# Routed attention of a decoder: light windows of all batches first, the heavy attention after, light probabilities normalised on VectorE

**Profile.** How to read it: one execution, slowest core, us unless ns; L and a number is a source line. 1 busy time by engine, 2 the same in 40 slices (tenths; PEclk the granted TensorE clock), 3 DMA queues, 4 the chain that set the end, 5 groups by cost and what they waited for, 6 DMA issues and landing times.

```text
span 2186.2 us, 34242 instructions
## 1 busy us (share of the span) xinstructions
PE 1869.7 (86%) x12130; PEld 1327.5 (61%) x12130; DVE 1158.7 (53%) x3009; ACT 884.8 (40%) x1939; POOL 415.5 (19%) x561
## 2 busy tenths in 40 slices
PE   6976175999999999980999995777999998779998
PEld 5753053686776876760577784665666665247776
DVE  7746764564664655657566558774333333242223
ACT  3434321664664655643344343331222221533443
POOL 3332001341441432430000005540000001100000
PEclk9978565999999999995899997996999999779999
DMA  6200000000000000000000001210000000000000
GB/s 238 92 22 0 0 1 0 1 2 1 2 1 1 2 1 1 1 1 0 1 1 0 0 0 62 74 61 30 15 15 29 14 14 0 1 20 20 19 19 19
DMA packets 11336, 42.82 MB, mean 20 GB/s; under 512 B 3424, under 2 KB 3552, under 8 KB 10720
## 3 DMA queue, kind: packets, MB, share of 16 engines
q1 hardware_dynamic: 11232, 41.44, 5.6%
HBM read 40.39 MB, written 1.05 MB: 19 GB/s over the span
## 4 chain that ended last, share of the span: by engine, by line
PE 71%; issue 11%; DVE 10%; POOL 4%; ACT 3%; DMA 0%; DVEq 0%; POOLq 0%; SPq 0%; ACTq 0%
PE psum L2064 10%; PE psum L1439 7%; PE psum L1393 7%; PE psum L1400 6%; PE psum L2045 5%; PE psum L2047 5%; PE psum L2052 5%; PE psum L1367 3%; PE psum L1736 2%; PE psum L1717 2%; PE psum L622 2%; DVE xn L238 1%; PE psum L1407 1%; PE psum L1448 1%; PE psum L1373 1%
## 5 line engine op out<-in xcount | busy, mean ns | idle before, releaser
L1344 POOL TENSOR_SCALAR work<-work 128x589 f32<-128x589 f32 x256 | 191.2, 761 | 390.5 <-DVE work L1549 390.5
L2064 PEld LDWEIGHTS psum<-work 128*128 128x128 f32 x2048 | 237.5, 192 | 26.8 <-issue 26.8
L1544 DVE TENSOR_SCALAR_CACHE_REDUCE work<-psum 128x589 f32<-128x589 f32 x256 | 190.9, 766 | 111.7 <-PE psum L1393 111.7
L2064 PE MATMUL psum<-work 128*128 128x128 f32 x2048 | 237.7, 275 | 0.0
L1493 ACT ACTIVATE work<-work 128x589 f32<-128x589 f32 x256 | 200.3, 790 | 50.7 <-DVE work L1544 50.2
L2093 ACT ACTIVATE work<-psum 128x512 f32<-128x512 f32 x128 | 76.4, 597 | 247.0 <-PE psum L2047 247.0
L1393 PE MATMUL psum<-work 64*128 64x384 f32 (+1 forms) x1024 | 161.9, 434 | 3.4 <-DVE work L1544 3.4
L2159 DVE TENSOR_TENSOR work<-work,psum 128x512 f32<-128x512 f32 x128 | 88.0, 688 | 133.4 <-ACT work L2093 133.1
L1439 PE MATMUL psum<-work 128*64 128x128 f32 (+1 forms) x2560 | 154.2, 275 | 0.7 <-DVE work L1555 0.4
L1439 PEld LDWEIGHTS psum<-work 128*64 128x64 f32 (+1 forms) x2560 | 138.8, 136 | 17.5 <-issue 16.1
L1400 PE MATMUL psum<-ident,work 128*128 128x128 f32 x1024 | 139.2, 279 | 0.0
(11 more groups left out here) (338 smaller groups left out, 3213.1 us busy)
## 6 DMA issues: line engine op xcount, KB each, us to landing
work<-in_bias_dram SPq DMA_DIRECT2D x32, 616.0 KB, 3.8
work<-in_experts_dram SPq DMA_DIRECT2D x8, 768.0 KB, 4.2
work<-in_experts_dram SPq DMA_DIRECT2D x8, 514.0 KB, 3.6
mats<-in_mats_dram SPq DMA_DIRECT2D x1, 2560.0 KB, 13.3
mats<-in_mats_dram SPq DMA_DIRECT2D x1, 2048.0 KB, 18.1
rows<-in_rows_dram SPq DMA_DIRECT2D x1, 1160.0 KB, 7.8
x<-in_x_dram SPq DMA_DIRECT2D x1, 1024.0 KB, 5.5
out_dram<-x SPq DMA_DIRECT2D x4, 256.0 KB, 2.2
```

Source lines behind the costliest of these rows:

```text
L1344: pool.tensor_scalar(probs, probs, rec_a[:, d % T, j:j + 1], 1.0, ALU.mult, ALU.mult)\
L1544: dve.tensor_scalar(pr_a[:, d % T, j, :], psum[:, scores_at(j)], -1.0, None, ALU.mult, ALU.min, accum_out=nm_a[:, d % T, j:j + 1]).then_in ...
L2064: ins_ = pe.matmul(bank(4 + i % 2)[:, t * P:t * P + P], h_m[:, i % 2, f, t * P:t * P + P], wts[:, e, off + f * P:off + f * P + P], start=( ...
```

**Timings so far.**

| what | value |
|---|---|
| time, median of 3 runs | 2192.34 us (2191.91 to 2196.12) |
| profiled execution, its own time | 2188.01 us |
| its span | 2186.2 us |
| busy over the span: TensorE (PE) | 1869.7 us, 86% |
| VectorE (DVE) | 1158.7 us, 53% |
| ScalarE (ACT) | 884.8 us, 40% |
| GpSimd (POOL) | 415.5 us, 19% |

**Task.**

```python
HEADS, DH = (8, 64);  WIN = 128;  NQ, NKV = (128, 256)      # B = 4 batches, S = 512 tokens, D = 128
def coor_descent(s, k):                                     # 50 rounds over the 512 routing scores
    def body(_, ab):
        a, b = ab
        a = EPS * (logk - logsumexp((s + b) / EPS));  b = -relu(s + a)
        return (a, b)
    ...
def route(x, routing_token, num_tokens):
    scores = coor_descent(einsum('bnd,d->bn', x, routing_token), k)
    return top_k(scores, num_tokens)
def light_local_attn(...):                                  # 4 windows of 128 tokens, 8 heads
    attn = softmax(einsum('bwhid,bwhjd->bwhij', q, k));  out = einsum('bwhij,bwhjd->bwhid', attn, v)
    return out @ wo
def heavy_attn(...):                                        # 128 routed queries, 256 routed keys, 8 heads
    v = v * scores_kv
    attn = softmax(einsum('bhid,bhjd->bhij', q, k));  out = einsum('bhij,bhjd->bhid', attn, v)
    return out @ wo
# x = x + gate * (light + heavy result scattered back to its 128 tokens)
```

**Change tried.** The hardware loop is unrolled and split into two. First all 16 light units run (one window of one batch, all 8 heads), while the projections of the next batch, the descent and the first rankings are placed between them; then the heavy attention of the 4 batches runs, with the gathering and the projections of the next batch between its steps. Heads are taken in pairs, j = 0 and 1 in the lower and the upper 64 partitions. Probabilities are normalised before they are transposed, by VectorE for the light units and by GpSimd for the heavy ones; the product with v is written transposed (v is the stationary operand), so the later transposition of the output is gone. GpSimd also makes the placement matrices.

```diff
-            with pe.Fori(0, B) as b:
-                ...
+            for n in range(NI):
+                item(0, n)
+            for u in range(UL + 3):
+                b, w = divmod(u, T)
+                if u < UL:
+                    scores(u)
+                if u >= 3:
+                    av(u - 3)
+                if 2 <= u < UL + 2:
+                    turn_half(u - 2, 0)
+                if b + 1 < B:
+                    item(b + 1, 3 * w)
+                if 2 <= u < UL + 2:
+                    turn_half(u - 2, 1)
+                if b + 1 < B:
+                    item(b + 1, 3 * w + 1)
+                    item(b + 1, 3 * w + 2)
+                if b >= 1 and w == 2:
+                    light_out(b - 1)
+                ...
+            for b in range(B):
+                more = b + 1 < B
+                heavy_scores(b, 0)
+                heavy_scores(b, 1)
+                if more:
+                    spread(b + 1, 1)
+                    gather(b + 1, 0)
+                heavy_turn(b, 0)
+                if more:
+                    routed_keys(b + 1)
+                heavy_turn(b, 1)
+                if b + 2 < B:
+                    spread(b + 2, 0)
+                heavy_av(b, 0)
+                if more:
+                    routed_values(b + 1)
+                heavy_av(b, 1)
+                if more:
+                    gather(b + 1, 1)
+                    turn_place(b + 1)
+                heavy_out(b)
+                if more:
+                    routed_queries(b + 1)
+                spread_out(b)
...
+            def av(u):
+                ...
+                        ins_ = pe.matmul(bank(5)[DH * j:DH * j + DH, i * P:i * P + P],
+                                         v_l[:, b % 2, w, h * DH:h * DH + DH], pT_l[:, u % 2, j, i * P:i * P + P],
+                                         start=True, stop=True)
...
+            for u in range(UL + 2):
+                ...
+                if u >= 2:
+                    copy_pT(u - 2, 0, u % 2, 4)
+                if u < UL:
+                    probs(u, 0, 2)
+                if u >= 2:
+                    copy_pT(u - 2, 1, u % 2, 4)
+                if more and 3 * w < NQK:
+                    evacuate(b + 1, 3 * w)
+                if u < UL:
+                    probs(u, 2, 5)
+                ...
+                if w == 3 and b < ROUNDS:
+                    descent_log(2 + b, (ROUND - 1) % 2, k_ln[:, 1:2])
+                    if b + 1 < ROUNDS:
+                        descent_exp(3 + b, bias=k_exp[:, 1:2])
...
+            def invert(u):
+                slot, n = (u % 3, HF) if u < UL else ((u - UL) % 2, HF // 2)
+                dve.wait_ge(l_probs, u + 1)
+                if u >= UL:
+                    dve.reciprocal(rec_l[:, slot, 0:n], sums_l[:, slot, 0:n]).then_inc(l_rec, 1)
+                    return
+                step(dve.reciprocal(rec_l[:, slot, 0:n], sums_l[:, slot, 0:n]))
+                probs = pr_l[:, slot, :].rearrange("p (h k) -> p h k", h=n)
+                dve.tensor_tensor(probs, probs, rec_l[:, slot, 0:n].unsqueeze(2).to_broadcast([P, n, P]),
+                                  ALU.mult).then_inc(l_norm, 1)
...
+            PARTS = ((0, 6), (6, 11), (11, 15), (15, 16))
+            EARLY = {12: (0, 0), 13: (0, 0), 14: (0, 1), 15: (0, 1), 16: (1, 0), 17: (1, 0)}
+            for u in range(UL + 3):
+                b, w = divmod(u, T)
+                if 1 <= u <= UL:
+                    invert(u - 1)
+                if u < UL:
+                    max_of(u)
+                if b < ROUNDS and w == 3:
+                    descent_steps(b, *PARTS[w])
+                if u >= 3:
+                    copy_oT(u - 3)
+                if b + 1 < B:
+                    for n in range(max(3 * w, NQK), 3 * w + 3):
+                        evacuate(b + 1, n)
+                if b >= 1 and w == 2:
+                    add_light(b - 1)
+                if b < ROUNDS and w < 3:
+                    descent_steps(b, *PARTS[w])
+                if b < ROUNDS and w == 3:
+                    descent_turn(b)
+                ...
+            for b in range(B):
+                more = b + 1 < B
+                max_of(heavy_unit(b, 0))
+                max_of(heavy_unit(b, 1))
+                if b >= 1:
+                    add_heavy(b - 1)
+                if more:
+                    rank(b + 1, 1, 0)
+                invert(heavy_unit(b, 0))
+                if more:
+                    rank(b + 1, 1, 1)
+                invert(heavy_unit(b, 1))
+                if more:
+                    rank(b + 1, 1, 2)
+                    rank(b + 1, 1, 3)
+                if b + 2 < B:
+                    for t in range(T):
+                        rank(b + 2, 0, t)
+                route_out(b)
...
+            def normalise(u):
+                slot, n = (u - UL) % 2, HF // 2
+                probs = pr_l[:, slot, :].rearrange("p (h k) -> p h k", h=n)
+                pool.wait_ge(l_rec, u + 1 - UL)
+                pool.tensor_tensor(probs, probs, rec_l[:, slot, 0:n].unsqueeze(2).to_broadcast([P, n, HF * P // n]),
+                                   ALU.mult).then_inc(l_norm, 1)
```

More of the change, by code:

```diff
@@ L1604, in flamingo_kernel @@
         NKC = NKV // P
[L1605 to L1609, removed]
+        UL, NPW = B * T, NBF
@@ new lines, in flamingo_kernel @@
+        lw = carve({"q": 2 * NBF * S, "k": 2 * NBF * S, "v": 2 * T * HF * DH, "pr": 3 * HF * P, "pT": 2 * HF * P,
+                    "oT": NBF * S, "placeq": T * NQ, "placek": T * NKV, "nm": 3 * HF, "sums": 3 * HF, "rec": 3 * HF,
+                    "wsk": NKC, "wsq": 2})
+        q_l = lw["q"].rearrange("p (n i q) -> p n i q", n=2, i=NBF)
+        k_l = lw["k"].rearrange("p (n i q) -> p n i q", n=2, i=NBF)
+        v_l = lw["v"].rearrange("p (n t c) -> p n t c", n=2, t=T)
+        pr_l = lw["pr"].rearrange("p (n k) -> p n k", n=3)
@@ L1658, in flamingo_kernel @@
[L1658 to L1665, removed]
-        def route1_pool(pool, step, use, done):
[L1668 to L1677, removed]
+        wsk, wsq = lw["wsk"], lw["wsq"]
@@ new lines, in flamingo_kernel, with item_bank @@
+        LITEMS = [(kind, i) for i in range(NBF) for kind in "qk"] + [("v", i) for i in range(T)]
+        NI, NQK = len(LITEMS), 2 * NBF
+        UPFRONT = [6, 7, 4, 5]
+        def item_bank(b, n):
+            return bank(UPFRONT[n % 4] if b == 0 else 6 + n % 2)
+        l_item, l_qk, l_v = sem("l_item"), sem("l_qk"), sem("l_v")
+        l_scores, l_max, l_probs = sem("l_scores"), sem("l_max"), sem("l_probs")
+        l_rec, l_norm = sem("l_rec"), sem("l_norm")
+        l_turned, l_pT = sem("l_turned"), sem("l_pT")
@@ L1704, in scores @@
[L1704 to L1718, removed]
@@ new lines, in scores @@
+            def scores(u):
+                b, w = divmod(u, T)
+                if w == 0:
+                    pe.wait_ge(l_qk, NQK * (b + 1))
+                if u == 0:
+                    pe.wait_ge(d_exp.sem, d_exp.at(1, 1))
+                if u >= 2:
+                    pe.wait_ge(l_probs, u - 1)
+                for i in range(NBF):
+                    for j in range(2):
+                        at = slice(DH * j, DH * j + DH)
+                        ins_ = pe.matmul(bank(2 * (u % 2) + j)[:, i * P:i * P + P],
+                                         q_l[at, b % 2, i, w * P:w * P + P], k_l[at, b % 2, i, w * P:w * P + P],
+                                         start=True, stop=True)
+                ins_.then_inc(l_scores, 1)
@@ new lines, in turn_half @@
+            def turn_half(u, j):
+                if j == 0:
+                    pe.wait_ge(l_norm, u + 1)
+                    if u == 0:
+                        pe.wait_ge(l_v, T)
+                    if u >= T and u % T == 1:
+                        pe.wait_ge(l_added, u // T)
+                if 2 * u + j >= 1:
+                    pe.wait_ge(l_pT, 2 * u + j)
+                for i in range(NBF):
+                    ins_ = pe.transpose(bank(4)[:, i * P:i * P + P], pr_l[:, u % 3, (j * NBF + i) * P:(j * NBF + i + 1) * P],
+                                        ident[:, :])
+                ins_.then_inc(l_turned, 1)
@@ new lines, in light_out, with turn_scores @@
+            def light_out(b):
+                pe.wait_ge(l_oT, T * (b + 1))
+                pe.wait_ge(l_pT, 2 * (T * b + T + (0 if b < B - 1 else -1)) + 2)
+                for t in range(T):
+                    for i in range(NBF):
+                        ins_ = pe.matmul(bank(4)[:, t * P:t * P + P], oT_l[:, i, t * P:t * P + P],
+                                         mat("L1_ffn_wo_light", i * P), start=(i == 0), stop=(i == NBF - 1))
+                ins_.then_inc(l_light, 1)
+            def turn_scores():
+                pe.wait_ge(d_exp.sem, d_exp.at(1, ROUNDS + 2))
+                pe.wait_ge(l_v, T * B)
+                for t in range(T):
```

(220 more changed lines are left out.)

459 lines of the change are left out of this document (184 added, 275 removed).

**After the run.** The kernel now needs 3.3% less time.

| | before | changed |
|---|---|---|
| time, median of 4 launches | 2192.12 us | 2119.56 us (2113.46 to 2125.78) |
| ratio to before, 95% interval | | 0.9666 (0.9629 to 0.9702) |
| profiled execution: its own time, its span | 2188.01, 2186.2 us | 2113.46, 2111.7 us |
| the part, from the descent's start to the last sum in x | 327.8 us | 257.3 us |

The kernel is faster by 72.6 us, 3.3%; the part itself shortens by 70.5 us in the profiles. So 70.5 is the number to explain. Each profile is one launch; the changed kernel's was the fastest of its four.

The account below looks back on a forecast made before the run. A loop through exponentials and VectorE, not TensorE, was to bound the light units, a chain the heavy batches. Light 140 + 10 + 8 + 7 and heavy 83 gave about 250 us instead of 328, so 2114 us, between 2085 and 2150.

Parts of the forecast that it names:

- The descent's time in the open, at half the clock, is hidden: Stretch until 1056 us: 48 descent steps of about 0.78 us, 38 us in all, now fill VectorE beside the light units.
- A light unit takes 8 to 9 us, set by the loop of exponentials, row sums, normalising and maximum: Light units: loop of exponentials, row sums, normalising, next maximum, plus descent and copies on VectorE; about 140 us for 16.
- the table loads and waits: Light units: ScalarE's table loads and waits in the descent add 10 us to the units' 140.
- the drain: After the light units: 7 us to drain.
- TensorE bounds nothing in the light units: Light units: with paired heads and no output transposition, TensorE no longer sets the pace; a loop does, 8 to 9 us a unit.
- 8 us before the first scores: Start of the changed part: 8 us pass before the first scores.
- Heavy: 20 us a batch, 83 in all, as a chain through all engines: Heavy attention: scores to output in a chain, with eight ranking tiles on VectorE; about 20 us a batch, 83 in all.
- The way to be slower: 13 us a unit and 30 us a heavy batch, near 2205 us: Light units and heavy batches: in-order engines wait for one another at each single bank; chance of slower 0.04.

**Why the prediction was right.**

The forecast was 2114 us, a gain of 78; measured were 2119.56 and 72.6, within the range of 2085 to 2150. The main cause of the gain is that the descent and the ranking behind it no longer run ahead of the light units, where TensorE was busy for 18.4 of 62.5 us, but between them. With the descent alone put back in front the part of the kernel that changed took 284.6 us and not 257.3, and with three rankings in front too 311.7, against 327.8 before. The kernel before had the descent and one ranking there, so the order's share of the 70.5 us that the part gained lies between 27 and 54; an estimate is some 37, the 54.4 less two rankings of 8.7 us. The second cause is cheaper work on TensorE, by taking the two heads of a pair in turn from the two halves of the partitions: undone alone it costs 19.8 us (14 by the ratios of the launches), undone on top of the other 13.1, and with both undone the part takes 324.8 us.

- *The descent's time in the open, at half the clock, is hidden.* Right: the first maximum came 17.7 us after the descent's start and not 81.9. Yet VectorE's work was not free among the units: with the descent alone put first, the first maximum came 44.0 us later and the light units took 16.6 us less; with 42 of its 48 steps left out (33 us of VectorE's time) the part was 10.7 us shorter. The steps that were paid are mostly the four in the third unit of each batch, which VectorE does only after its waits for TensorE: without them that unit went from 13.0 to 9.9 us. What is said of the kernel before, that all 8 rows are ranked ahead of its loop, is not so: one ranking of eight was (four tiles before 1056 us), and seven ran inside the loop, whose turns took 63 to 65 us.
- *A light unit takes 8 to 9 us, set by the loop of exponentials, row sums, normalising and maximum.* Right in size: 36.3 us for four. Three of four units take 7.1 to 8.2 us, as the loop has it. The long one (13.0 us, the third of its batch) holds a thing that the sum didn't have: VectorE waits 2.4 us for a projection of v and 2.9 us for the previous batch's output projection, in its fixed order. For the units, the table loads and waits, and the drain 140 + 10 + 7 us were forecast and 157.8 measured; that this is met so closely is luck. From the last unit's maximum to the first heavy one it was 25.1 us, some 16 more than a unit and not 7, with TensorE busy for 21.3 of them; what the descent leaves in the fourth unit of three batches (its last step, and ScalarE's logarithm, exponential and table loads) cost 2.1 us each time (8.2 against 6.1 us with the descent put first), 6 and not 10 in all.
- *TensorE bounds nothing in the light units.* This step failed. VectorE's two waits in the long unit are for TensorE, which is busy for 11.6 of its 13.0 us. With the heads unpaired, so that a matmul record of the scores takes 0.13 us and not 0.08, the light units took 10.4 us more and the heavy attention 7.7. The second batch of that run was no longer (36.4 against 36.3 us); most of the loss came in units at a lower granted clock, one of which took 12.6 us at 0.50 with TensorE busy for 12.0. With the descent and three rankings put first, the same edit cost 2.4 us a batch at full clock (32.5 against 30.0 us). So VectorE with the descent and TensorE are close to each other, and where VectorE has less to do, or the clock is lower, TensorE sets the pace.
- *8 us before the first scores.* Mis-sized, and by itself more than the 7 us by which the part came out longer than forecast (257.3 against 250): 17.7 us to the first maximum. ScalarE first scales the inputs until 989.3 us, then shares its time between eight copies of projections, the descent's first exponentials and two table loads of 1.28 us.
- *Heavy: 20 us a batch, 83 in all, as a chain through all engines.* Right in size: 20.9, 23.3, 20.6 and 17.0 us, 81.8 in all. The chain is not what the rows show: in the first of these batches TensorE is busy for 20.3 of the 20.9 us, so TensorE fills it nearly alone.
- *The way to be slower: 13 us a unit and 30 us a heavy batch, near 2205 us.* The third unit of three batches took 13.0 to 13.8 us, the others and the heavy batches did not. With the forecast's other terms that way adds up to 353 us for the part, which is near 2217 us and not 2205.

The Trainium skill, in TensorEngine Tiling (Array Packing), section Overview, names up to 2x where a contraction is 64 long or less, and in Tiling Modes that different tiles of the array can load weights and multiply in parallel. The traces agree with the direction: 0.13 to 0.08 us for a score matmul with 64 rows, a factor of 1.5.

That the normalising stands on VectorE is not part of the gain: with it on GpSimd the part took 243.2 us, 14.1 less.

**What to carry to other kernels.**

A serial stretch on one engine, during which the others idle, can be hidden: find independent work of a later stage to lay over it, and expect to pay back the part in which its engine also paces that work (here 17 of 44 us). Where in the order the hidden steps stand decides what they cost: five steps in a unit in which VectorE would have waited cost 0.1 us, four behind a wait that was on the path cost their full 3.1. Where several engines work in fixed orders, cost the units one by one: the unit with an extra wait, here the output projection of the batch before, took 13.0 us and the others 7.1 to 8.2. An engine that is not full can still sit on the path: add time to it alone and see.

**What the runs showed of the hardware.**

With the light probabilities normalised on GpSimd, a descent step on VectorE that starts while GpSimd multiplies is held back: seven steps took 0.90 to 1.51 us and not 0.74, and each of them ended 0.53 to 0.55 us after GpSimd's multiplication did. The mean over two batches was 802 ns and not 738. The maxima, which read PSUM, were not held: they took 1.17 us beside it, and 1.22 in the changed kernel. From the timelines of GpSimd and of VectorE in that kernel:

```profile
1040.68 1.90 POOL L1657 TENSOR_TENSOR work<-work 128x1024 f32<-128x1024 f32 x1 [5.92 <-DVE work L2127]
```

```profile
1040.52 1.17 DVE L2121 TENSOR_REDUCE work<-psum 128x8 f32<-128x1024 f32 x1
1041.61 0.68 DVE L2132 COPY work<-psum 128x512 f32<-128x512 f32 x1
1042.21 0.92 DVE L2098 SCALAR_TENSOR_TENSOR junk<-d_e,d_sum,k_inv 8x512 f32<-8x512 f32 x1
1043.16 0.74 DVE L2098 SCALAR_TENSOR_TENSOR junk<-d_e,d_sum,k_inv 8x512 f32<-8x512 f32 x1
```

The step that starts at 1042.21 us, 0.37 us before GpSimd ends at 1042.58, is the only long one of its group. The Trainium skill, in SBUF — State Buffer, section SBUF: two separate sides, says that VectorE with two SBUF inputs and GpSimd reading SBUF exclude each other for a whole instruction; the trace agrees, and since only the first step after the maximum meets GpSimd, it cost little here.
